# Attention of a small vision tower: 64x64 matmul tiles in two phases, K and V without block-diagonal copies

### What does this kernel compute?

```python
h = tokens(x)                                      # conv, layer norm, dense: (64, 49, 128)
qkv = rms_norm(layernorm(h)) @ w_qkv               # q, k, v: 8 heads of 64
q, k = apply_rope(q), apply_rope(k)
attn = softmax(einsum('bhnd,bhmd->bhnm', q, k) * 64 ** -0.5)
h = h + einsum('bhnm,bhmd->bhnd', attn, v) @ w_out
...
top_p = two largest of softmax(hn @ Wg), made to sum to 1  # hn = layernorm(h)
for i in range(2):                                 # every expert on every token
    a = gelu(einsum('btd,edf->ebtf', hn * top_p[..., i], W1) + b1)
    out = out + einsum('ebtf,efd->btd', a, W2) + sum(b2)
h = h + out
```

### What does the change do?

`k_hi`, `k_lo`, `v_hi` and `v_lo` lose their zero blocks: K is kept as [128, 4, 392], V as it comes out of its projection. Their splits are one instruction each, and the clearing of the four tiles at the start is gone. Scores, logits, the sums of the probabilities and the weighting are matmuls on 64x64 tiles of the array, of half the weight rows and columns. They are issued in two phases: phase 0 uses the two tiles on the diagonal (rows h, columns e = h), phase 1 the other two. An odd image of a pair now lies on the lower half of the partitions of scores and probabilities, and the columns go by head; VectorE puts the order right when it normalises. On TensorE the phases lie between the two halves of Q's projection; on ScalarE the exponentials move to the head of the slot, one slot later than before, and the inverse of the sums follows; on VectorE the low part of the probabilities comes ahead of K's rotary terms; on GpSimd the low parts of K and Q change places. (Where the old body of a function is left out below, it stands in the kernel above; semaphore declarations and a few waits are left out too.)

```diff
-        k_hi = sb("k_hi", [128, PAIRS, GI, 2 * TAB], F16, two)
-        k_lo = sb("k_lo", [128, PAIRS, GI, 2 * TAB], F16, two)
-        v_hi = [sb(f"v_hi{i}", [128, GI, PAIRS, D], F16, two) for i in range(2)]
-        v_lo = [sb(f"v_lo{i}", [128, GI, PAIRS, D], F16, two) for i in range(2)]
...
             def _(pool):
-                for t in (k_hi, k_lo, *v_hi, *v_lo):
-                    nc.gpsimd.memset(t[:, :, :, :].bitcast(F32), 0.0).then_inc(kv_fill, 1)
...
+            k_hi = sb("k_hi", [128, PAIRS, T], F16, own)
+            k_lo = sb("k_lo", [128, PAIRS, T], F16, own)
+            v_hi = [sb(f"v_hi{i}", [128, GI // 2, PAIRS * D], F16, own) for i in range(2)]
+            v_lo = [sb(f"v_lo{i}", [128, GI // 2, PAIRS * D], F16, own) for i in range(2)]
...
+            def halves(phase):
+                for i in range(GI // 2):
+                    for e in range(2):
+                        yield i, e, e ^ phase
+            def rows(part, width=TAB):
+                return slice(TAB * part, TAB * part + width)
+            def image(b):
+                return slice(b * N, b * N + N)
+            def keyed(i, h):
+                return slice((h * GI // 2 + i) * N, (h * GI // 2 + i) * N + N)
...
+                    if side == Q and swapped == 0 and exists(before(g, j, 3)):
+                        weigh_inputs(*before(g, j, 3))
+                    if side == Q and swapped == 1:
+                        halves_done(g, j)
+                        if exists(before(g, j, 1)):
+                            scores_inputs(*before(g, j, 1))
+                    pe.matmul(to, lo, x_hi[odd][:, :, 0:WIDE], start=False, stop=True).then_inc(proj_done, 1)
...
-                def scores(g, j):
-
-                    n = PAIRS * g + j
-                    pe.wait_ge(qk_hi_done, 3 * n + 3)
+                def scores_inputs(g, j):
+                    n = PAIRS * g + j
+                    pe.wait_ge(qk_hi_done, 2 * n + 2)
                     pe.wait_ge(v_lo_done, min(n + 3, V_ITEMS) if known(g) else n + 3)
...
+                def scores(g, j, phase):
+                    for i, e, h in halves(phase):
+                        b = 2 * i + e
+                        mm = pe.matmul(psum[rows(e, N), BANK_SCORES, keyed(i, h)], q_hi[rows(h), j, image(b)],
+                                       k_hi[rows(h), j, image(b)], start=True, stop=True)
+                    mm.then_inc((scores_half, scores_done)[phase], 1)
+                def maxima(g, j):
+                    n = PAIRS * g + j
+                    pe.wait_ge(low_k_done, n + 1)
+                    pe.wait_ge(low_q_done, n + 1)
                     pe.wait_ge(neg_done, n + 1)
-                    pe.wait_ge(low_k_done, 2 * n + 2)
-                    pe.wait_ge(low_q_done, n + 1)
                     if not (known(g) and n == 0):
                         pe.wait_ge(prob_done, 2 * n)
                     pe.matmul(psum[:, LG, 0:T], heads_r[:, :], neg_max[:, j % 2, :], start=True, stop=False)
...
+                def logits(g, j, phase):
+                    n = PAIRS * g + j
+                    for i, e, h in halves(phase):
+                        b = 2 * i + e
+                        to = psum[rows(e, N), LG, keyed(i, h)]
+                        pe.matmul(to, k_hi[rows(h), j, image(b)], q_hi[rows(h), j, image(b)], start=False, stop=False)
+                        pe.matmul(to, k_hi[rows(h), j, image(b)], q_lo[rows(h), j, image(b)], start=False, stop=False)
+                        mm = pe.matmul(to, k_lo[rows(h), j, image(b)], q_hi[rows(h), j, image(b)], start=False,
+                                       stop=(phase == 1 and i == GI // 2 - 1))
+                    mm.then_inc((logits_half, logits_done)[phase], 1)
+                def weigh_inputs(g, j):
                     n = PAIRS * g + j
                     pe.wait_ge(prob_lo_done, n + 1)
-                    if not (known(g) and n == 0):
-                        pe.wait_ge(log_den_done, n)
-                    pe.matmul(psum[:, DEN, 0:T], headrows[:, :], prob_hi[:, j % 2, :], start=True, stop=False)
-                    pe.matmul(psum[:, DEN, 0:T], headrows[:, :], prob_lo[:, j % 2, :], start=False, stop=True).then_inc(den_done, 1)
                     if j == 0:
                         pe.wait_ge(v_lo_done, GI // 2 * (g + 1))
                     if not (known(g) and n == 0):
+                        pe.wait_ge(log_den_done, n)
                         pe.wait_ge(heads_done, n)
...
+                def weigh(g, j, odd, phase):
+                    n = PAIRS * g + j
+                    half = GI // 2 * N
+                    for e in range(2):
+                        h = e ^ phase
+                        for part, p in enumerate((prob_hi, prob_lo)):
+                            mm = pe.matmul(psum[rows(h), DEN, e * half:e * half + half], headrows[rows(e, N), rows(e)],
+                                           p[rows(e, N), j % 2, h * half:h * half + half], start=(part == 0), stop=(part == 1))
+                    if phase == 1:
+                        mm.then_inc(den_done, 1)
+                    for i, e, h in halves(phase):
+                        to = psum[rows(h), OUT, (e * GI // 2 + i) * N:(e * GI // 2 + i) * N + N]
+                        values_of = slice(j * D + HD * h, j * D + HD * h + HD)
+                        pe.matmul(to, v_hi[odd][rows(e, N), i, values_of], prob_hi[rows(e, N), j % 2, keyed(i, h)], start=True, stop=False)
+                        pe.matmul(to, v_hi[odd][rows(e, N), i, values_of], prob_lo[rows(e, N), j % 2, keyed(i, h)], start=False, stop=False)
+                        mm = pe.matmul(to, v_lo[odd][rows(e, N), i, values_of], prob_hi[rows(e, N), j % 2, keyed(i, h)], start=False, stop=True)
+                    mm.then_inc((weigh_half, pv_done)[phase], 1)
...
+                def halves_done(g, j):
+                    if exists(before(g, j, 2)):
+                        pe.wait_ge(logits_half, PAIRS * g + j - 1)
+                    if exists(before(g, j, 3)):
+                        pe.wait_ge(weigh_half, PAIRS * g + j - 2)
                 def slot(g, j, odd):
                     out_proj = j == 3 and exists(g - 1) and not (known(g) and g > LAST)
+                    first, second, third = before(g, j, 1), before(g, j, 2), before(g, j, 3)
+                    odd3 = odd if j >= 3 else 1 - odd
                     if exists(g):
-                        project(g, j, odd, K)
+                        project(g, j, odd, K, 0)
+                        project(g, j, odd, K, 1)
                     if out_proj:
                         project_out(g - 1, 0)
                     if exists(g) and exists(v_item(g, j, odd)):
                         values(*v_item(g, j, odd))
                     if out_proj:
                         project_out(g - 1, 1)
-                    if exists(before(g, j, 2)):
-                        logits(*before(g, j, 2))
+                    if j == 1 and exists(g - 3):
+                        spread(g - 3, 1)
+                    if exists(second):
+                        maxima(*second)
+                        logits(*second, 0)
                     if out_proj:
                         project_out(g - 1, 2)
                     if exists(g):
...
+                        project(g, j, odd, Q, 0)
+                    else:
+                        if exists(third):
+                            weigh_inputs(*third)
+                        pe.ldweights(headrows[:, :], tile_position=(0, 0))
+                    if exists(third):
+                        weigh(*third, odd3, 0)
+                    if exists(g):
+                        project(g, j, odd, Q, 1)
+                    else:
+                        halves_done(g, j)
+                        if exists(first):
+                            scores_inputs(*first)
+                        pe.ldweights(headrows[:, :], tile_position=(0, 0))
+                    if exists(first):
+                        scores(*first, 0)
+                    if exists(second):
+                        logits(*second, 1)
+                    if exists(third):
+                        weigh(*third, odd3, 1)
+                    if exists(first):
+                        pe.wait_ge(scores_half, PAIRS * g + j)
+                        pe.ldweights(headrows[:, :], tile_position=(0, 0))
+                        scores(*first, 1)
...
-                    for h in range(2):
-                        rows = slice(TAB * h, TAB * h + TAB)
-                        nc.scalar.activation(k_hi[rows, j, :, TAB * h:TAB * h + N],
-                                             images(k_sum[rows, j % 2, :]), ACT.Copy).then_inc(qk_hi_done, 1)
+                    nc.scalar.activation(k_hi[:, j, :], k_sum[:, j % 2, :], ACT.Copy).then_inc(qk_hi_done, 1)
...
+                    nc.scalar.activation(v_hi[odd][:, p, :], psum[:, BANK_V, :], ACT.Copy).then_inc(v_hi_done, 1)
...
                 def slot(g, j, odd):
```

(95 more changed lines are left out.)

### What did one profiled run look like?

One profiled execution on the slowest core, in us unless ns is written; L12 is line 12 of the kernel. 1 busy time (PEld: TensorE's weight loads), 2 busy tenths in 40 slices (PEclk: granted clock), 3 DMA queues, 4 the chain that ended last, 5 costly groups with the idle time before them and its releaser, 6 DMA issues. The chain is left out here.

```text
span 675.4 us, 14545 instructions
## 1 busy us (share of the span) xinstructions
PE 607.7 (90%) x4358; PEld 467.3 (69%) x4390; DVE 538.3 (80%) x882; ACT 486.0 (72%) x820; POOL 498.2 (74%) x471
## 2 busy tenths in 40 slices
PE   2599966899889898998987899999999999999997
PEld 1255535777777777777755678787878878787885
DVE  4332225798888888888866999999999999999996
ACT  0055654677767777677756688888888888888895
POOL 6231113998778787787833789898989999898996
PEclk9699986999999999999997999999999999999999
DMA  8877800000000000000003000000000000000000
GB/s 200 227 195 209 218 22 1 1 2 2 1 2 2 1 1 0 0 0 1 3 2 124 0 2 13 0 13 1 12 0 0 12 0 12 0 12 0 12 1 12
DMA packets 9219, 22.29 MB, mean 33 GB/s; under 512 B 1276, under 2 KB 2428, under 8 KB 9180
## 3 DMA queue, kind: packets, MB, share of 16 engines
q1 hardware_dynamic: 7776, 18.80, 10.2%
q10 hardware_dynamic: 1404, 2.98, 1.8%
HBM read 20.17 MB, written 1.61 MB: 32 GB/s over the span
## 5 line engine op out<-in xcount | busy, mean ns | idle before, releaser
L1275 POOL TENSOR_TENSOR hidden<-act_out 128x392 f32<-128x392 f32 x256 | 276.1, 1096 | 49.6 <-ACT act_out L1233 43.7
L1233 ACT ACTIVATE act_out<-scaled,vec 128x784 f32<-128x784 f32 x256 | 237.7, 946 | 47.6 <-POOL hidden L1275 24.0
L1170 DVE TENSOR_TENSOR scaled<-psum,scales 128x784 f32<-128x784 f32 x256 | 243.6, 969 | 14.8 <-PE psum L1106 9.3
L1125 PE MATMUL psum<-hidden,w_sb 128*128 128x392 f32 x384 | 157.0, 491 | 0.0
L1104 PE MATMUL psum<-f_hi,w_hi 128*128 (+1 forms) x256 | 144.4, 564 | 2.8 <-DVE f_lo L1161 2.2
L1106 PE MATMUL psum<-f_hi,w_lo 128*128 (+1 forms) x256 | 87.8, 343 | 0.0
L1105 PE MATMUL psum<-f_lo,w_hi 128*128 (+1 forms) x256 | 87.6, 342 | 0.0
L884 DVE TENSOR_TENSOR term<-psum,const 128x392 f32<-128x392 f32 x128 | 68.1, 563 | 19.8 <-PE psum L601 18.6
L1125 PEld LDWEIGHTS psum<-hidden,w_sb 128*128 128x128 f32 x384 | 70.3, 188 | 0.8
L1104 PEld LDWEIGHTS psum<-f_hi,w_hi 128*128 128x128 f32 x256 | 48.9, 191 | 30.0 <-DVE f_lo L1161 2.3
L1105 PEld LDWEIGHTS psum<-f_lo,w_hi 128*128 128x128 f32 x256 | 49.1, 192 | 25.8
(11 more groups left out here) (157 smaller groups left out, 1220.8 us busy)
## 6 DMA issues: line engine op xcount, KB each, us to landing
patch<-in_patches SPq DMA_DIRECT2D x28, 367.5 KB, 4.3
shifts<-in_shifted_w SPq DMA_DIRECT2D x4, 600.0 KB, 12.8
scales<-in_w SPq DMA_DIRECT2D x8, 256.0 KB, 4.7
w_sb<-in_w SPq DMA_DIRECT2D x8, 256.0 KB, 5.6
out<-result SPq DMA_DIRECT2D x8, 196.0 KB, 1.9
patch<-in_patches ACTq DMA_DIRECT2D x4, 367.5 KB, 13.3
scales<-in_w_qkv ACTq DMA_DIRECT2D x1, 768.0 KB, 24.8
const<-in_consts ACTq DMA_DIRECT2D x1, 329.5 KB, 21.4
```

The lines of the kernel that those rows point to most:

```text
L1125: pe.matmul(to, w2_sb[:, c, :], hidden[:, c % HIDDEN, :], start=(c == 0), stop=False).then_inc(down_done, 1)
L1170: nc.vector.tensor_tensor(scaled[:, c % DEPTH, :].rearrange("p (i t) -> p i t", i=2), psum[:, c % DEPTH, 0:T].unsqueeze(1).broadcast_to([1 ...
L1233: nc.scalar.activation(act_out[:, c % DEPTH, :], scaled[:, c % DEPTH, :], ACT.Gelu, bias=vec[:, V_B1 + c:V_B1 + c + 1]).then_inc(gelu_done, 1)
L1275: nc.gpsimd.tensor_tensor(hidden[:, c % HIDDEN, :], act_out[:, c % DEPTH, 0:T], act_out[:, c % DEPTH, T:2 * T], ALU.add).then_inc(hidden_d ...
```

### How long did it take before?

| | before |
|---|---|
| time, median of 3 (lowest to highest) | 679.21 us (676.88 to 681.55) |
| the profiled execution: span | 675.4 us |
| PE (matmul) busy | 607.7 us, 90% |
| DVE (VectorE) busy | 538.3 us, 80% |
| ACT (ScalarE) busy | 486.0 us, 72% |
| POOL (GpSimd) busy | 498.2 us, 74% |
| granted TensorE clock, mean | 0.972 |

### What was expected?

It took VectorE to bound the attention slot, TensorE next: 0.95 us a slot saved, cut to 0.75 by TensorE's extra work, times 34 slots gives 26 us. It predicted 653 us, 635 to 675 in 8 of 10 cases.

### What happened to the run time?

Run time went up by 4.4%.

| | before | after |
|---|---|---|
| time, median (lowest to highest) | 678.58 us (676.88 to 681.55) | 709.42 us (704.74 to 718.75) |
| ratio after to before, 95% interval | | 1.0441 (1.0388 to 1.0494) |
| the profiled execution: time, span | span 675.4 us | 709.20 us, span 707.4 us |
| attention, first V matmul to first feed-forward matmul | 260.4 us | 294.1 us |

The change made the kernel 30 us slower. One of the four runs of after, of 718.75 us, was in a slower state (granted clock 0.950, the other three 0.964 to 0.971) and is left out of the ratio. All of the loss lies in the attention: it is 33.7 us longer and begins 1.7 us earlier.

What follows compares the result with a forecast made beforehand.

Steps and rivals of the forecast that it cites:

- VectorE's round trips: Attention: VectorE takes part in every round trip of a slot, working about 6.4 of about 7.3 us.
- The gain forecast from cheaper splits: Attention, VectorE: one V split of about 0.74 us replaces four totalling 1.68 us, 0.95 us less a slot.
- The step that failed: Attention, TensorE: becomes the limit beside VectorE, so 0.75 of 0.95 us a slot arrives, over 34 slots 26 us.
- TensorE's extra work: Attention: logits and weighting 0.7 to 0.8 us each instead of 0.6, plus phase hand-over; about 0.5 us more a slot.
- ScalarE's new order: Attention: no cost forecast; ScalarE loses 0.9 us of V and 0.5 of K splits, but has slack and gives little.
- The overlap of tiles: Attention, TensorE: two half-size diagonal tiles run side by side, some 14 ns for each score matmul.
- the strongest way to the other side: Attention, TensorE: tiles don't overlap, 48 extra matmuls add 1.2 us a slot, phase waits 0.3; 690 us; slower by over 1%: 0.07.
- The hand-overs: Attention, TensorE: passing between the two phases costs 0.1 to 0.2 us a slot.

### Why was the prediction wrong?

- **What bounds the stage.** It was said that no engine is full and that VectorE's round trips set the slot, with TensorE next. The gain forecast from cheaper splits came: making only the splits of K and V cheap, with TensorE untouched, gave 649.9 us against 677.1, where 0.95 us a slot gives 647. The V split itself took 683 ns, forecast 740. But what ended was TensorE's wait for that split, 0.66 us a slot, down to TensorE's own work; 7 us more came where the pipeline fills, so that the total fits 0.95 us x 34 is in part luck.
- **The step that failed** is the one that takes TensorE's extra work, "about 0.5 us a slot more work on an engine with 0.7 us of slack", to cost 0.2 us a slot, 7 us in all ("so not all 0.95 us arrive: 0.75 us"). It cost 34 us, and ScalarE's new order, which the sum has at nothing, 24. The slack was counted twice: TensorE's idle time, 2.8 us in a group of four slots, is the very time that cheaper splits win; with it won, TensorE is busy 27.4 of 28.0 us in a group, and nearly all its extra work is loss. With that alone put right, at the prediction's own size of 0.5 us x 34 slots, the sum would have been 650 + 17 = 667 us, which is still inside its range; the two sizes below carried the result out of it.
- **The size of TensorE's extra work** was 0.87 us a slot, not 0.5: a group took 31.48 us with 64x64 tiles in two phases and 28.00 us with 128x128 matmuls in one piece, ScalarE's order being the same, and the kernel 685.7 against 651.6 us (the second one mixes heads in its products and so only times the work). By TensorE's busy time in a group, 30.9, 29.6 and 27.6 us with tiles in phases, full matmuls in phases and full matmuls in one piece, the phases cost more than the tiles: some 16 us in the kernel and 10, with 4 more at the loop's jump. The overlap of tiles was judged rightly (two start every 31 ns), so the strongest way to the other side, given as 48 matmuls more at 25 ns each, wasn't what happened. The hand-overs, put at 0.1 to 0.2 us a slot, took about 0.75 us: each phase puts a run of 49-column matmuls between projections, and the first projection matmul behind such a run holds up the next for 0.27 us or more in place of 0.19 with full matmuls and tiles alike. The Trainium skill (TensorEngine Tiling (Array Packing), Key Properties) says that a change of tiling mode, not of the tile alone, drains TensorE. The traces agree in kind: 0.12 us pass from the last tile to a projection where full matmuls leave 0.03, and 0.28 us from a projection to the sums in place of 0.19; that a drain is the reason isn't shown, and the page gives no price.
- **ScalarE's order was left out of the sum**, as an engine with slack. It cost 24 us, about as much as the splits won: the V split, for which ScalarE must wait until TensorE has projected V, stood ahead of the square, the copy of the scales and the norm of the group, and TensorE waited 1.97 us once a group for the copy, and 0.74 us for the V split in the slot behind. With these three put ahead of the V split the kernel took 685.7 us in place of 709.4. 12 us of it are the waits; the rest is, by one profile of each, time at half clock that went with them.
- **The main cause** of the 30 us lost is then twofold: 34 us for 64x64 tiles in two phases on an engine that had become the limit, and 24 us for ScalarE's work put behind a wait; 27 to 29 us of cheaper splits (by medians and by ratio) stand against them. The other changes of order gave nothing: with them, but without tiles, phases and the late group work, 651.6 us.
- **The loop's longer list.** TensorE's matmuls rose from 4,358 to 6,086 and the transfers of the instruction queue from 23 to 45. Once, where the loop jumps back, TensorE stood for 3.15 us with nothing to wait for, and two instruction transfers started just then, at 253.6 and 254.4 us; it stood there 3.2 to 3.4 us in all three traces with 64x64 tiles throughout. In those with 128x128 matmuls it didn't stand there at all, and in the kernel before no instruction transfer starts between 239.5 and 311.7 us, so its second round ran from what was already there. The Trainium skill (Runtime: NRT & Kernel Launch, Instruction fetch mechanics) says that TensorE's instruction memory takes 2,048 instructions, and that a taken branch whose target isn't in the current window of two pages forces a fetch. Counted in matmuls and weight loads, the body of two groups has 1,416 before and 2,280 after, so the trace agrees with the first figure as what a loop may hold; of a window of two pages (256 instructions each on that page) it shows nothing, since a body of 1,416 was not fetched again.

### What carries over to other kernels?

An engine's waits can be spent only once: if one part of a change wins them, another part can't also hide its work in them. Before adding work to TensorE, take the busy time of the round that would remain once the waits are gone (here 27.4 of 28.0 us) and add the new work in full, with every run of small matmuls put between large ones as an item of its own. And when a list of an engine with slack is reordered, look in each step for the wait at its head and for whoever waits for what now stands behind it.

### What did the runs show of the hardware?

- Two 64x64 tiles on the diagonal overlap nearly in full: a pair of 49-column matmuls started every 26 to 31 ns, one 128x128 matmul every 25 ns. So the tiles doubled the count of matmuls and within a run took about the same time; they saved nothing, because one block-diagonal 128x128 tile already served two heads.
- The granted clock isn't told by the share of busy time. In the changed kernel, with TensorE busy 31.1 of 33.95 us in a group, it fell to half (1.2 GHz) for 10.2 us and once more for 3.4 us in each of two groups, which so had a mean clock of 0.83 and took 5.7 us more:

```profile
193.30:203.50 10.20, 10.16 (x137) 8.19 (x137) 2.74 (x5) 2.30 (x5) 3.01 (x3) 0.50 0.01 2
...
271.80:282.00 10.20, 10.16 (x136) 8.29 (x137) 2.74 (x5) 2.30 (x5) 3.01 (x3) 0.50 0.01 2
288.80:292.20 3.40, 3.40 (x10) 2.64 (x10) 2.24 (x9) 0.12 (x1) 2.60 (x3) 0.51 0.00 0
```

  The long stretches began 0.9 us behind a wait of 1.97 us, and the projections' matmuls in them took 0.54 us in place of 0.35; the short ones began 2.7 us behind a wait of 0.73 or 0.74 us. A stretch of 3.4 us also followed the stall at the loop's jump. Behind three other waits of 1.97 us it stayed full (2.4 GHz). It stayed full through the loop with 128x128 matmuls in one piece, and in the kernel before, which waited 1.6 us once a group; with 64x64 tiles but ScalarE's group work ahead of the V split it fell in the loop only for 3.4 us, behind the jump. What makes it fall stays open.
- The time of an elementwise instruction went by its columns and not by its partitions: K's high part took 540 ns with 64x392 and 528 with 128x392 on ScalarE, its low part 967 and 943 on GpSimd, where spans are rough. The V split of 49x256 took 421 ns on VectorE and 378 on ScalarE, one of 128x512 683 and 598, so four small ones took 2.5 times as long as the single one that holds more data.
